# One division per head pair, and another rule for which PSUM bank is handed out

## The diff under test

`acquire` takes the lowest-numbered free bank instead of the first in the queue. A pair of heads gets two adjacent banks, seen as one tile of 1024 columns. Logarithm and exponential run once per pair over 1024 columns; two broadcast matmuls fill the two halves of one bank, one VectorE copy moves it to SBUF, and two VectorE multiplications follow. The division of the last pair moves into `emit_proj`: its first half before the first output matmul, its second half before the seventh.

```diff
     def acquire(self):
-        b = self.order.pop(0)
+        b = min(self.order)
+        self.order.remove(b)
         return b, self.free_gate[b]
+    def acquire_pair(self):
+        for j in (3, 2, 1, 0):
+            if 2 * j in self.order and 2 * j + 1 in self.order:
+                self.order.remove(2 * j)
+                self.order.remove(2 * j + 1)
+                return j, self.free_gate[2 * j] + self.free_gate[2 * j + 1]
+        raise RuntimeError("no adjacent psum pair free")
...
-        zb_sb = sb("zb_sb", [64, 1024], BF16)
+        zb_sb = sb("zb_sb", [128, 512], BF16)
...
-        psum = [ctx.enter_context(nc.psum_tensor(f"ps{i}", [128, 512], F32)) for i in range(8)]
+        psum2 = [ctx.enter_context(nc.psum_tensor(f"pp{j}", [128, 1024], F32)) for j in range(4)]
+        psum = [psum2[b // 2][:, 512 * (b % 2):512 * (b % 2) + 512] for b in range(8)]
...
+            def flush_div_a(k=1):
+                for _ in range(min(k, len(divq))):
+                    (pr, j, tkA, tkB) = divq.pop(0)
+                    P.op("scalar", lambda e, j=j: e.activation(
+                        out=zln2[0:1, :], in_=psum2[j][64:65, :], func=AF.Ln),
+                        waits=[("T", tkA), ("T", tkB)] + zln_free[0], inc="S")
+                    P.drain("scalar")
+                    vz = P.op("scalar", lambda e: e.activation(
+                        out=zr_sb[0:1, :], in_=zln2[0:1, :], func=AF.Exp, scale=-1.0),
+                        waits=zr_free[0], inc="S")
...
+            def flush_div_b(k=1):
+                for _ in range(min(k, len(divq2))):
+                    (pr, j, vz) = divq2.pop(0)
                     zbk, zbw = banks.acquire()
+                    P.op("tensor", lambda e, zbk=zbk: e.matmul(
+                        out=psum[zbk][0:64, :], lhsT=ones_sb[0:1, :], rhs=zr_sb[0:1, 0:512],
+                        start=True, stop=True),
+                        waits=[("S", vz)] + zbw, inc="T")
+                    tzb = P.op("tensor", lambda e, zbk=zbk: e.matmul(
+                        out=psum[zbk][64:128, :], lhsT=ones_sb[0:1, :], rhs=zr_sb[0:1, 512:1024],
+                        start=True, stop=True, tile_position=(0, 64)), inc="T")
+                    szb = P.op("vector", lambda e, zbk=zbk: e.tensor_copy(
+                        out=zb_sb[:, :], in_=psum[zbk]),
+                        waits=[("T", tzb)] + zb_free[0], inc="V")
+                    banks.release(zbk, [("V", szb)])
...
             for pr_grp in range(8):
                 grp = [2 * pr_grp, 2 * pr_grp + 1]
-                obk = {hh: banks.acquire() for hh in grp}
+                jj_pair, pair_gates = banks.acquire_pair()
...
-            flush_div_a(len(divq))
-            flush_div_b(len(divq2))
+            TS[t]["leftover"] = (flush_div_a, flush_div_b)
...
         def emit_proj(t):
+            fa, fb = TS[t]["leftover"]
+            fa(9)
...
                     for pr in range(8):
+                        if tc == 0 and half == 0 and pr == 6:
+                            fb(9)
```

More of the change, by code:

```diff
@@ L541, in v_slice @@
                 return v_st[:, off:off + ncol]
[L543 to L550, removed]
-                    P.drain("scalar")
[L552 to L557, removed]
@@ L559, in flush_div_b @@
-            def flush_div_b(k=2):
+            def flush_div_a(k=1):
+                nonlocal zln_free, zr_free
+                for _ in range(min(k, len(divq))):
[3 more added lines that the diff above has]
+                        waits=[("T", tkA), ("T", tkB)] + zln_free[0], inc="S")
+                    P.drain("scalar")
+                    vz = P.op("scalar", lambda e: e.activation(
+                        out=zr_sb[0:1, :], in_=zln2[0:1, :], func=AF.Exp, scale=-1.0),
+                        waits=zr_free[0], inc="S")
+                    zln_free[0] = [("S", vz)]
+                    divq2.append((pr, j, vz))
@@ new lines, in flush_div_b @@
+                    zr_free[0] = [("T", tzb)]
+                    szb = P.op("vector", lambda e, zbk=zbk: e.tensor_copy(
+                        out=zb_sb[:, :], in_=psum[zbk]),
+                        waits=[("T", tzb)] + zb_free[0], inc="V")
+                    banks.release(zbk, [("V", szb)])
+                    dsto = o_fm[0:64, pr * 512:pr * 512 + 512]
+                    vdo = P.op("vector", lambda e, j=j, d=dsto: e.tensor_tensor(
+                        out=d, in0=psum2[j][0:64, 0:512], in1=zb_sb[0:64, :], op=ALU.mult),
+                        waits=[("V", szb), ("T", prevT)], inc="V")
@@ new lines, in flush_div_b @@
+                    banks.release(2 * j, [("V", vdo)])
+                    ofm_by_pair[pr].append(("V", vdo))
+                    vdo2 = P.op("vector", lambda e, j=j: e.tensor_tensor(
+                        out=o_stage[0:64, :], in0=psum2[j][0:64, 512:1024],
+                        in1=zb_sb[64:128, :], op=ALU.mult),
+                        waits=ostg_free[0], inc="V")
+                    banks.release(2 * j + 1, [("V", vdo2)])
+                    zb_free[0] = [("V", vdo2)]
+                    sh = dma("gpsimd", o_fm[64:128, pr * 512:pr * 512 + 512],
+                             o_stage[0:64, :], "SH0",
+                             waits=[("V", vdo2), ("T", prevT)])
@@ L597, in emit_attn @@
+                    ostg_free[0] = [("SH0", sh)]
+                    ofm_by_pair[pr].append(("SH0", sh))
             for pr_grp in range(8):
                 grp = [2 * pr_grp, 2 * pr_grp + 1]
-                obk = {hh: banks.acquire() for hh in grp}
+                jj_pair, pair_gates = banks.acquire_pair()
+                obk = {grp[0]: (2 * jj_pair, pair_gates), grp[1]: (2 * jj_pair + 1, pair_gates)}
+                pair_j = {pr_grp: jj_pair}
                 pv_first = {hh: True for hh in grp}
@@ L695, in emit_attn @@
                     if ci == 0:
-                        flush_div_a(2)
+                        flush_div_a(1)
                     if ci == 2:
-                        flush_div_b(2)
+                        flush_div_b(1)
                 for items in pending:
@@ L701, in emit_attn @@
                         emit_pv(it)
-                for hh in grp:
-                    divq.append((hh, obk[hh][0], tk_last[hh]))
+                divq.append((pr_grp, jj_pair, tk_last[grp[0]], tk_last[grp[1]]))
                 if pr_grp in hooks:
                     hooks[pr_grp]()
-            flush_div_a(len(divq))
-            flush_div_b(len(divq2))
+            TS[t]["leftover"] = (flush_div_a, flush_div_b)
             TS[t]["ofm_pair"] = ofm_by_pair
```

## What the kernel has to compute

```python
def _L0_attn_ref(x, w_in, w_out):          # H=16, D=64, WIN=512
    q, k, v = jnp.split(jnp.einsum('bse,fe->bsf', x, w_in), 3, axis=-1)
    # per block of 512 queries: keys of the block before and of its own
    scores = jnp.einsum('bhnqd,bhnkd->bhnqk', qb, k2) * scale
    scores = jnp.where(valid, scores + bias, -jnp.inf)
    p = jax.nn.softmax(scores, axis=-1)
    o = jnp.einsum('bhnqk,bhnkd->bhnqd', p, v2)
    return jnp.einsum('bse,fe->bsf', o, w_out)
...
xn = _layernorm(x, axis=-1)                # x: 32 x 2048 x 1024 float32
x = x + _L0_attn_ref(xn, w_in, w_out) + _L0_ffn_ref(xn, weight_q, weight_scale, bias)
```

## Baseline

| | |
|---|---|
| median of 3 runs | 3135.43 us (3134.86 to 3201.72) |
| profiled execution, its own time | 3132.99 us |
| span of its slowest core | 3131.4 us |
| TensorE busy | 2277.8 us (73%) |
| ScalarE busy | 1572.0 us (50%) |
| VectorE busy | 1377.1 us (44%) |
| mean granted TensorE clock, slowest core | 0.772 |

### Profiler output for the unedited kernel

One profiled execution on the slowest core, in us unless ns is written; L12 is line 12 of the kernel. 1 busy time (PEld: TensorE's weight loads), 2 busy tenths in 40 slices (PEclk: granted clock), 3 DMA queues, 4 the chain that ended last, 5 costly groups with the idle time before them and its releaser, 6 DMA issues.

```text
span 3131.4 us, 40197 instructions; the slowest of 8 cores (3103.6 to 3131.4 us)
## 1 busy us (share of the span) xinstructions
PE 2277.8 (73%) x10368; PEld 1013.8 (32%) x10368; DVE 1377.1 (44%) x3448; ACT 1572.0 (50%) x3465; POOL 141.3 (5%) x266
## 2 busy tenths in 40 slices
PE   0277778687795877778687677877778577787877
PEld 0123334233342333334233233433334233333433
DVE  0445444453444455434554443455434444453424
ACT  0144482744726265382753538265382636628374
POOL 0000000000000000000000000000000000000000
PEclk9976869678696867868678696867868687696877
DMA  7420202002020200203002020200202011020100
GB/s 148 100 76 22 92 7 108 4 24 89 7 108 6 94 21 18 95 6 108 4 21 92 14 101 6 88 26 18 95 6 99 14 59 55 8 105 6 69 4 31
DMA packets 63127, 160.88 MB, mean 51 GB/s; under 512 B 6722, under 2 KB 6978, under 8 KB 62530
## 3 DMA queue, kind: packets, MB, share of 16 engines
q1 hardware_dynamic: 46066, 105.88, 9.9%
q0 software_dynamic: 16848, 52.45, 5.7%
HBM read 119.51 MB, written 37.75 MB: 50 GB/s over the span
## 4 chain that ended last, share of the span: by engine, by line
PE 52%; DVE 13%; DMA 12%; issue 7%; ACTq 7%; ACT 6%; DVEq 3%; SPq 0%; POOLq 0%
PE ps L627 15%; PE ps L653 9%; PE ps L724 8%; PE ps L474 8%; PE ps L736 7%; ACTq L123 6%; DMA x_tm<-x 5%; DMA wqk<-w2bf 5%; PE ps L566 3%; ACT pe_buf L668 3%; DVEq L123 3%; ACT zln L548 2%; DVE stt L294 2%; DVE stt L296 2%; PE ps L428 1%
## 5 line engine op out<-in xcount | busy, mean ns | idle before, releaser
L668 ACT ACTIVATE pe_buf<-ps,ebias_sb 128x128 bf16<-128x128 f32 (+4 forms) x2056 | 803.0, 492 | 309.1 <-PE ps L653 305.2
L682 DVE TENSOR_TENSOR pe_buf<-pe_buf,tripo_sb 128x128 bf16<-128x128 bf16 x1624 | 351.0, 224 | 862.2 <-ACT pe_buf L668 825.1
L627 PE MATMUL ps<-pe_buf,v_st 128*65 128x128 bf16 (+3 forms) x2272 | 515.3, 381 | 142.9 <-DVE pe_buf L682 140.4
L474 PE MATMUL ps<-xn_fm,wqk 128*128 128x512 bf16 x2048 | 462.1, 382 | 54.5 <-DMA wqk<-w2bf 48.8
L653 PE MATMUL ps<-q_fm,k_st 64*128 64x384 bf16 (+3 forms) x1696 | 428.9, 398 | 78.3 <-ACT pe_buf L668 65.3
L627 PEld LDWEIGHTS ps<-pe_buf,v_st 128*65 128x65 bf16 x2272 | 275.6, 157 | 386.3 <-issue 319.5
L486 ACT CAST q_fm<-ps 128x512 bf16<-128x512 f32 x128 | 74.9, 585 | 612.6 <-PE ps L474 612.6
L566 PE MATMUL ps<-zr_sb,ones_sb 1*64 1x512 bf16 x256 | 127.8, 569 | 339.2 <-ACT pe_buf L668 304.3
L474 PEld LDWEIGHTS ps<-xn_fm,wqk 128*128 128x128 bf16 x2048 | 196.1, 98 | 317.8 <-issue 99.1
L285 DVE BATCH_NORM_STATS2 stbn<-x_tm 128x6 f32<-128x512 f32 x64 | 43.6, 682 | 550.5 <-DMA x_tm<-x 550.5
L724 PE MATMUL ps<-wout_sb,o_fm 128*128 128x512 bf16 x1024 | 256.8, 408 | 1.1 <-DMA o_fm<-o_stage 1.1
(11 more groups left out here) (52 smaller groups left out, 1739.5 us busy)
## 6 DMA issues: line engine op xcount, KB each, us to landing
wqk<-w2bf SPq DMA_DIRECT2D x128, 512.0 KB, 4.0
x_tm<-x SPq DMA_DIRECT2D x16, 2048.0 KB, 8.4
out<-outhf POOLq DMA_DIRECT2D x128, 256.0 KB, 2.3
o_fm<-o_stage POOLq DMA_DIRECT2D x128, 64.0 KB, 1.9
k_st<-w POOLq DMA_DIRECT2D x2, 2048.0 KB, 16.0
w2bf<-k_st SPq DMA_DIRECT2D x2, 2048.0 KB
wv_sb<-wv POOLq DMA_DIRECT2D x1, 2048.0 KB, 18.6
wout_sb<-wout POOLq DMA_DIRECT2D x1, 2048.0 KB, 18.0
```

What stands on the lines that cost most here:

```text
L474: tk = P.op("tensor", lambda e, b=b, ec=ec, fp=fp, fi=fi: e.matmul(out=psum[b][:, :], lhsT=wqk_buf[fp][:, 1024 * fi + 128 * ec:1024 * fi + ...
L627: slp=slp, first=pv_first[hh], lastp=lastp: e.matmul(out=psum[ob][0:65, c0:c0 + cw], lhsT=vsl, rhs=pe_buf[:, 512 * slp + (c0 - qsp):512 * ...
L668: sl_pe=sl_pe, ecol=ecol: e.activation(out=pe_buf[:, 512 * sl_pe + a0 - qsk:512 * sl_pe + a1 - qsk], in_=psum[b][:, a0 - qsk:a1 - qsk], fu ...
L682: tsel=tsel, mw=ta1 - m0: e.tensor_tensor(out=pe_buf[:, 512 * sl_pe + m0 - qsk:512 * sl_pe + m0 - qsk + mw], in0=pe_buf[:, 512 * sl_pe + m ...
```

## On the chip

Change in run time: +62.1%.

| | before | after |
|---|---|---|
| median of 10 runs | 3135.07 us | 5074.58 us |
| ratio, 95% interval | | 1.6213 [1.6178, 1.6247] |
| span of the slowest core, profiled execution | 3131.4 us | 5071.3 us |
| mean granted TensorE clock, that core | 0.772 | 0.683 |

The account below looks back on a forecast made before the run. The prediction took ScalarE to set attention's pace before, and waits for reused PSUM banks after. It summed 3135 + 1400 (attention) + 340 (QKV) + 250 (transposes, output projection) = 5125 us, and predicted 5100 us, range 4500 to 5700.

Parts of the forecast that it names:

- The link between two scores: Attention: all scores get bank 0, each waiting for the previous exponential; 0.73 us beside the exponential, 2250 us in all.
- these places: Attention: row-sum step and second half's PV matmuls lie in the same chain, estimated 4.5 us a pair, 580 us.
- Attention was to grow by 1400 us: Attention stage: growth left after what overlaps, from links of 2250 us and other places of 580 us.
- Its time before: Attention in the kernel before: taken as about 1310 us, 91 us in twelve blocks and less in four.
- forecast 340: QKV: each of 384 groups waits for its copy out, 390 us, less 50 us of present DMA waits.
- forecast 150 us: Transposes: estimated to add 150 us under the same rule for free banks.
- forecast 100: Output projection: estimated to add 100 us under the same rule for free banks.
- The way to the other side: Attention: score chain hides behind PV matmuls, only 165 us of saved ScalarE work shows, 2970 us; faster by over 2%: 0.03.
- ScalarE sets the pace of attention: Attention: ScalarE was the limit while TensorE ran ahead; if it stayed so, savings of about 1.3 us a pair.
- a clock falling in the gaps: TensorE clock: falling in the gaps, it would add more time; no size given, not in the sum.

## Review

### Why the prediction was right

The forecast was 5100 us, in a range of 4500 to 5700, with 0.96 for slower by over 2%. Measured were 5074.6 us, 1.6213 times the time before [1.6178, 1.6247].

**The cause.** A freed PSUM bank was handed out again at once, because the lowest number and not the longest-free bank was taken. TensorE ran its matmuls in the order written and stood still until ScalarE or VectorE had read that bank: 1145 us ahead of score matmuls, where it had been 65. The rule alone, put into the old kernel, took 5347 us; the new kernel with the queue back, and everything else of the change kept, took 3184 us, against 3133 before. Of 1940 us, 1890 are this one line. The Trainium skill, page Perfetto Trace Analysis, section Optimizing Tensor Performance, says that independent matmul groups should rotate through different PSUM banks, so that the evacuation of one overlaps the matmuls of the next. The trace agrees: a QKV group of eight matmuls takes 2.71 us where it waits for the copy of the one before, and 1.73 us before, where it doesn't.

**The link between two scores.** One score and its exponential were said to form a link of a chain. It was put at 0.38 us from matmul to exponential, the exponential, and 0.2 us back, plus 0.15 us for wider tiles: 0.73 us beside the exponential. The trace after shows 0.87 us from one exponential to the next with 128 columns (0.37 of them the exponential) and 1.50 us with 512 (0.69 of them), that is 0.50 and 0.81 us beside it, 0.66 over the four widths. A full pair of heads has four links of each of four widths, 0.87, 1.09, 1.30 and 1.50 us, together 19.0 us. Three more places hold up the chain by about 1.6 us each: logarithm and reciprocal, the broadcast and its copy, the last eight PV matmuls. With some 0.3 us of smaller delays a pair takes 24.15 us, against 12.5 before. The forecast had 4.5 us for these places.

**What was mis-sized.** Attention was to grow by 1400 us and grew by 1106. Its new length was right: 2250 us of links and 580 us for the other places, less some 120 for overlap, for which no reason was given, make 2710 us, and 12 x 185.0 + 4 x 114.5 = 2678 us were measured. Its time before was the term that was mis-sized: it was taken as 1310 us (91 us in twelve blocks), and is 12 x 104.5 + 4 x 79.4 = 1572 us. The 91 us are about the stage from its first PV matmul on (1509.6 to 1602.0 us in one block), without its head. In that head TensorE waited 8.6 to 10.5 us in each of 15 blocks for masks that stood on VectorE behind the next block's statistics, 142.9 us of wait in all; in the slower kernel this wait is 0.1 us, since the statistics now end in time.

QKV grew by 304 us net, forecast 340. The transposes grew by 218 us, forecast 150: beside 0.82 us of wait for the copy in each of 16 groups, the rounding chain on VectorE now shares the lowest banks with them, and a group waited 3.3 us for it twice a block. The first group waited 3.8 us more, which counts in attention's growth, about 60 of the 1106 us. The output products grew by 304, forecast 100. There each row tile takes 10.1 us instead of 6.9, as the banks have to wait for VectorE's four operations on each half (1.68 and 1.16 us ahead of the two halves). And once a block some 8 us go to the last pair's division, of which TensorE is idle 4.4 us for 64 rows that go by DMA. The last part was not in the forecast at all. The errors, 294 and 36 us too much, 68 and 204 too little, nearly cancel: that the sum was right to 0.5% is in part luck.

**The rival that failed.** The way to the other side was that only the saved ScalarE work shows, 1.3 us a pair or 165 us in all. With the queue back, where this could be seen, ScalarE was busy 137 us less and the kernel took 3184 us, 51 more than before. A full pair took 12.45 us, against 12.50 before. With the last division also back at the end of attention, the stage took 104.0 us for 75.3 us of ScalarE work, and 104.0 us for 82.3 before: the copies taken off ScalarE were replaced by waiting. TensorE ends each pair with eight PV matmuls (up to 2.34 us), after which ScalarE waits up to 1.9 us for the next scores, in the kernel before and in these. So that ScalarE sets the pace of attention, as the forecast began, was not borne out, and the 165 us did not come. This hardly touched the forecast time, since the chain set it. What exactly holds a pair at 12.5 us with the queue stays open.

**The clock.** It was held possible that a clock falling in the gaps adds time. In QKV it stayed at 1.00, the level of 2.4 GHz, in spite of a 0.82 us gap every 2.7 us; in attention it went from 0.63 to 0.51, close to the level of 1.2 GHz, with TensorE busy 66% of the stage before and 48% after. The price is small: score matmuls rose from 398 to 414 ns, PV matmuls from 381 to 399 and those of the attention output from 408 to 437, an estimated 27 + 41 + 30 us if all of it stood in the chain (1696 x 16, 2272 x 18 and 1024 x 29 ns). With the lowest rule in attention alone the mean clock was lower still (0.65) and the time 755 us less. The Trainium skill, page TensorE: Matmul & The Clock Gate, section A second HAM failure mode: psum-queue depth-cycling, reports that short idle times between matmul groups made the clock swing between its levels. The QKV stage doesn't agree: the granted clock was 1.00 over a window of 65 us with such a gap after every group.

### What to carry to other kernels

When buffers are handed out while the program is written, the order of the free list decides how far the next user stands behind the last one; a queue gives the longest distance, the lowest number gives none. Look for the next user of a tile before counting instructions: two banks gave back 1500 of 1940 us, and the rest of the queue 390 more. An engine that looks busy may still not be the limit, so test a saving on it against the wait that follows: 7 us less of ScalarE work a block bought nothing, and a division moved later moved most of its wait with it.

### What the runs showed that was not expected

The worth of the new division changes sign with the bank rule: about 270 us less with the lowest rule (5347 to 5075 us), 51 us more with the queue (3133 to 3184 us). With the queue, on one and the same core, most of the loss comes from the division's place: 3103.9 us before, 3116.2 with the new form at the old place, 3154.2 at the new place. One Ln over 1x1024 takes 1.02 us and one reciprocal exponential 1.06 us, against 0.58 and 0.63 us for 1x512, so that merging two into one saves about 0.35 us a pair. And an exchange two banks deep between TensorE and ScalarE already hides most of the round trip (3573 us against 5075 with one bank and 3184 with the queue). Two independent heads are written in turn here; whether it needs that, no run shows.
